# New places for positions, row splits and projections, and queries rearranged by DMA, in a layer of attention between two mixtures of experts

## The edit

The low pieces of a tile are subtracted after the next tile's products; the second half's normalised rows are transposed after two projections; tiles 2 and 3 of `first_rows` go behind the second half's positions; expert 0's rows are split before the low pieces of `w2`, with the gates between; the queries of heads 1 to 15 are copied by SyncE's DMA queue into two buffers; values are read from `vtok`, widened to 32 columns. Keys and queries exchange the order of piece and replica.

```diff
-            qstage = sba("qstage", [P, NT, 4, 2, HD])
-            vtok = sba("vtok", [P, NT, KVH, VW])
+            qstage = [sba(f"qstage{b}", [P, NT, 2, 2, 2 * HD]) for b in range(2)]
+            vtok = sba("vtok", [P, NT, KVH, VP])
...
+            def stage_heads():                       # sync
+                sp.wait_ge(s_rhi, NT)
+                sp.wait_ge(s_rlo, NT)
+                for h in range(1, H):
+                    if h == 2:
+                        sp.wait_ge(s_t, Q0CH)
+                    elif h > 2:
+                        sp.wait_ge(s_t, Q0CH + NCH * (h - 3) + QCH[1] + 1)
+                    for s in range(2):
+                        for r in range(2):
+                            q = qtok[:, :, h, s, :, :].rearrange("p t a d -> p t (a d)")
+                            sp.dma_start(qstage[h % 2][:, :, s, r, :], q).then_inc(s_qstage[h % 2], 16)
             experts(0)
+            stage_heads()
             experts(1)
...
-                def head(h, hh, last):               # gpsimd
-                    for u in range(8):
-                        scale(h, u)
-                        for k in range(4):
-                            if u == STAGE[k] and not last:
-                                stage(h + 1, k // 2, k % 2)
-                        if u == 5 and not last:
-                            pool.wait_ge(s_pv, 2 + 8 * h)
-                            stage_values(h + 1, 1 - hh)
...
+                for h in range(H):
+                    for u in range(8):
+                        scale(h, u)
...
-                for g in range(NG):                  # scalar, attention
-                    layer_norm(1, g)
+                layer_norm(1, 0)
                 for t in range(NT):
                     values(t)
+                    if t == 1:
+                        layer_norm(1, 1)
                     if t >= 1:
                         first_parts(t - 1)
...
-                    first_rows(l, g)                 # tensor, router
+                    first_rows(l, g, range(2) if g == 0 else range(2, NT))
...
-                for g in range(NG):                  # tensor, attention
-                    transposed_chunks(1, g)
+                transposed_chunks(1, 0)
                 for t in range(NT):
+                    if t == 2:
+                        transposed_chunks(1, 1)
...
-                        mm = pe.matmul(o, vst[hh][:, kb, :], pT[u % 2][:, kb * P:(kb + 1) * P], start=(kb == 0), stop=(kb == t))
+                        mm = pe.matmul(o, vtok[:, kb, h // 4, :], pT[u % 2][:, kb * P:(kb + 1) * P], start=(kb == 0), stop=(kb == t))
...
-                split_lo(NE * l, 0)                  # vector, experts
+                split_lo(NE * l, 0, 0)
+                for g in range(NG):
+                    gates(l, g)
                 split_rows(NE * l)
+                split_lo(NE * l, 0, 1)
...
                 for t in range(NT):                  # vector, attention
                     terms(t)
-                    if t >= 1:
-                        second_parts(t - 1)
+                    if t >= 2:
+                        second_parts(t - 2)
+                second_parts(NT - 2)
                 second_parts(NT - 1)
```

More of the change, by code:

```diff
@@ L269, in build @@
             ropa, ropb, roped = ([spare[:, (2 * k + b) * (QW + KW):(2 * k + b + 1) * (QW + KW)] for b in range(2)] for k in range(3))
-            ktok = exps_[:, 0:4, :].rearrange("p b (t k r a d) -> p (b t) k r a d", t=NT // 4, k=2 * KVH, r=2, a=2)
+            ktok = exps_[:, 0:4, :].rearrange("p b (t k a r d) -> p (b t) k a r d", t=NT // 4, k=2 * KVH, a=2, r=2)
             pT = [weightsT[:, b, :] for b in range(2)]
-            vst = [sba(f"vst{b}", [P, NT, VP]) for b in range(2)]
             attT = normed[:, 0:H // 2 * 4 * P].rearrange("p (i j n) -> p i j n", i=H // 2, j=4)
@@ L344, in build @@
         s_kcs = sem("scalar_keys_copied")
-        s_qstage = sem("queries_staged")
-        s_vstage = sem("values_staged")
+        s_qfirst = sem("first_head_staged")
+        s_qstage = [sem(f"queries_staged{b}") for b in range(2)]
         s_att = sem("head_pair_transposed")
@@ L534, in attention @@
                 pool.memset(vtok[:, :, :, HD:VW], 1.0).then_inc(s_att0, 1)
-                for b in range(2):
-                    pool.memset(vst[b][:, :, :], 0.0).then_inc(s_att0, 1)
+                pool.memset(vtok[:, :, :, VW:VP], 0.0).then_inc(s_att0, 1)
                 for t in range(NT):
@@ L543, in attention, with stage_first @@
                     pool.tensor_tensor(roped[t % 2][:, :], ropa[t % 2][:, :], ropb[t % 2][:, :], ALU.add).then_inc(s_roped, 1)
[L545 to L551, removed]
+                def stage_first(half, r):
+                    q = qtok[:, 4 * half:4 * half + 4, 0, :, :, :].rearrange("p t s a d -> p t s (a d)")
+                    pool.tensor_copy(qstage[0][:, 4 * half:4 * half + 4, :, r, :], q).then_inc(s_qfirst, 1)
                 def scale(h, u):
@@ L583, in attention @@
                     for r in range(2):
[L584 to L592, removed]
+                        stage_first(g, r)
+                for h in range(H):
+                    for u in range(8):
+                        scale(h, u)
             scatter(0)
@@ L664, in first_parts @@
                     act.activation(qtok[:, t, :, :, 0, :].bitcast(F32R), r[:, 0:QW].rearrange("p (h s d) -> p h s d", h=H, s=2), ACT.Copy)
-                    act.activation(ktok[:, t, :, :, 0, :].bitcast(F32R), r[:, QW:].rearrange("p (k d) -> p k d", d=HD)[:, :, None, :].to_broadcast([P, 2 * KVH, 2, HD]), ACT.Copy).then_inc(s_rhi, 1)
+                    act.activation(ktok[:, t, :, 0, :, :].bitcast(F32R), r[:, QW:].rearrange("p (k d) -> p k d", d=HD)[:, :, None, :].to_broadcast([P, 2 * KVH, 2, HD]), ACT.Copy).then_inc(s_rhi, 1)
                 def keys(g, kh, s):
@@ L679, in attention @@
                     if t == NT - 1:
-                        act.wait_ge(s_att0, 5)
+                        act.wait_ge(s_att0, 4)
                         for kh in range(KVH // 2):
@@ L814, in router, with first_rows @@
                     mm.then_inc(s_pos, 1)
-                    first_rows(l, g)
-            def first_rows(l, g):
-                for t in range(GT * g, GT * (g + 1)):
+                    first_rows(l, g, range(2) if g == 0 else range(2, NT))
+            def first_rows(l, g, tiles):
+                for t in tiles:
                     pe.wait_ge(s_chosen, NT * l + t + 1)
@@ L890, in keys @@
                         for j in range(GT):
-                            src = ktok[:, GT * g + j, 2 * kh:2 * kh + 2, :, :, :].rearrange("p s r a d -> p (s r a d)")
+                            src = ktok[:, GT * g + j, 2 * kh:2 * kh + 2, :, :, :].rearrange("p s a r d -> p (s a r d)")
                             mm = pe.transpose(pbank(KEY_BANK[g] + kh)[:, j * P:(j + 1) * P], src, ident)
                         mm.then_inc(s_kT, 1)
-                for g in range(NG):
-                    transposed_chunks(1, g)
+                transposed_chunks(1, 0)
                 for t in range(NT):
+                    if t == 2:
+                        transposed_chunks(1, 1)
                     if t % GT == 0:
@@ L913, in attention, with queries @@
                 keys(1)
-                def queries(c, bank):
+                def queries(h, c, bank):
                     for j in range(4):
-                        src = qstage[:, 4 * c + j, :, :, :].rearrange("p k r d -> p (k r d)")
+                        src = qstage[h % 2][:, 4 * c + j, :, :, :].rearrange("p s r d -> p (s r d)")
                         mm = pe.transpose(pbank(bank)[:, j * P:(j + 1) * P], src, ident)
@@ L923, in attention @@
                 pe.wait_ge(s_kcs, 2 * KVH)
-                pe.wait_ge(s_qstage, 4)
+                pe.wait_ge(s_qfirst, 4)
                 for c in range(2):
-                    queries(c, 5 + c)
+                    queries(0, c, 5 + c)
                 def scores(h, hh, u, s):
@@ L965, in next_queries @@
                         pe.wait_ge(s_pt, Q0CH + NCH * h + QCH[qc] + 1)
-                        pe.wait_ge(s_qstage, 4 * h + 4 + 2 * qc + 2)
-                        queries(qc, 5 + QCH[qc] % 2)
+                        pe.wait_ge(s_qstage[(h + 1) % 2], 64 * ((h + 1) // 2 if (h + 1) % 2 == 0 else h // 2 + 1))
+                        queries(h + 1, qc, 5 + QCH[qc] % 2)
                 def values(h, hh, u, last):
@@ L976, in values @@
                         pe.wait_ge(s_attev, h + 1)
-                        pe.wait_ge(s_vstage, h + 1)
                     row = VP * (2 * hh + t // 4)
@@ L1149, in split_rows, with split_lo @@
                     dve.tensor_tensor(dlo[:, :, :], rows, dhi[:, :, :].bitcast(F32), ALU.subtract).then_inc(s_dsplit, 1)
-                def split_lo(n, b):
-                    for j in range(4):
+                def split_lo(n, b, layer=None):
+                    for j in range(4) if layer != 1 else ():
```

(15 more changed lines are left out.)

## The program it belongs to

```python
x = x + 0.5 * ffn(layernorm(x))        # layer 0 of the experts
x = x + attention(layernorm(x))
x = x + 0.5 * ffn(layernorm(x))        # layer 1, the same weights

# ffn: top 2 of 8 experts, at most 320 rows for each expert
probs = softmax(xr @ Wg); gate_vals, expert_idx = top_k(probs, 2)
pos = position of each assignment among those of its expert; kept = pos < 320
h = relu(dispatched @ w1[e])           # 256 -> 1024
expert_out = h @ w2[e]                 # 1024 -> 256, back to the tokens, times the gates

# attention: 16 heads, 4 key heads, two score maps of depth 16 for each head
q = rope(x @ Wq); k = rope(x @ Wk); v = x @ Wv
scores = softmax(causal(q . k / 4))    # for both maps
diff = softmax(causal(scores[0] - lam * scores[1]))
out = rmsnorm(diff @ v) @ Wo
```

## Baseline

| what | value |
|---|---|
| device time, median of 3 runs (lowest to highest) | 829.4 us (829.3 to 831.09) |
| the profiled execution: its own time, its span | 832.66 us, 830.8 us |
| busy: TensorE, VectorE, ScalarE, GpSimd | 701.2, 625.2, 483.8, 372.8 us |
| first rotation product to the end of the last low piece | 206.03 to 238.41 us |
| one head in the chain of waits (two like rows) | 327.60 and 351.09 us |
| GpSimd in the heads, waiting for VectorE's reciprocals (L565) | 116.5 us in 110 waits |
| first transposes of expert 1's rows in layer 1 (L835) | 693.55 us |

### Profiler output for the unedited kernel

The page is one execution under the profiler, slowest core; times in us unless marked ns, Lnnn a source line. Parts: engine busy times, 40 slices in busy tenths (PEclk is TensorE's granted clock), DMA queues, the critical chain, the costliest instruction groups (busy, mean ns, idle before and its releaser), DMA issues.

```text
span 830.8 us, 14704 instructions
## 1 busy us (share of the span) xinstructions
PE 701.2 (84%) x4876; PEld 589.7 (71%) x4876; DVE 625.2 (75%) x1551; ACT 483.8 (58%) x1132; POOL 372.8 (45%) x602
## 2 busy tenths in 40 slices
PE   5589999945748999999999999999995768999991
PEld 4389999943336766667667766667675648999991
DVE  5755675636978999999999999999995765675653
ACT  2244564511277787888888878888873224554540
POOL 1622113213536766666666666666650172123121
PEclk9989999975987999999999999999998679999996
DMA  9876648940000000000000000000000027644205
GB/s 204 295 251 223 210 134 247 272 156 1 0 1 0 2 2 1 2 1 1 1 1 2 1 2 1 1 2 1 2 2 0 1 93 230 207 133 171 104 11 164
DMA packets 47805, 65.02 MB, mean 78 GB/s; under 512 B 4230, under 2 KB 41098, under 8 KB 47744
## 3 DMA queue, kind: packets, MB, share of 16 engines
q1 hardware_dynamic: 43904, 55.95, 22.2%
q0 software_dynamic: 3840, 8.32, 2.8%
HBM read 47.53 MB, written 18.91 MB: 80 GB/s over the span
## 4 chain that ended last, share of the span: by engine, by line
PE 56%; DVE 17%; ACT 11%; issue 9%; DMA 4%; POOL 2%; SPq 1%; POOLq 0%; DVEq 0%
PE ps L981 9%; ACT exps_ L705 8%; PE ps L942 6%; DVE nmax L1251 6%; PE ps L867 5%; PE ps L866 5%; PE ps L868 5%; PE ps L956 5%; PE ps L848 4%; PE ps L850 4%; PE ps L849 4%; DVE exps_ L1271 2%; POOL dispatched L495 2%; PE ps L821 2%; ACT weightsT L719 2%
## 5 line engine op out<-in xcount | busy, mean ns | idle before, releaser
L705 ACT ACTIVATE exps_<-ps,nmax 128x1024 f32<-128x1024 f32 (+7 forms) x256 | 191.1, 747 | 47.6 <-DVE nmax L1251 46.3
L1251 DVE TENSOR_REDUCE nmax<-ps 128x1 f32<-128x1024 f32 (+7 forms) x256 | 190.7, 745 | 33.4 <-PE ps L943 33.4
L565 POOL TENSOR_SCALAR exps_<-exps_,zlam,zrec 128x1024 f32<-128x1024 f32 (+7 forms) x128 | 120.5, 941 | 119.4 <-DVE zrec L1257 117.5
L942 PE MATMUL ps<-kst,qst 128*128 128x512 f32 (+3 forms) x384 | 130.7, 405 | 24.6 <-ACT exps_ L705 23.6
L981 PE MATMUL ps<-weightsT,vst 128*32 128x128 f32 x1152 | 150.2, 276 | 0.0
L515 POOL DMA_INDIRECT xpert_rows_by_assignment<-ysb,place x48 | 51.0, 1062 | 184.3 <-ACT ysb L640 168.3
L1164 DVE SCALAR_TENSOR_TENSOR hlo<-ps,hhi 128x320 fp32r<-128x320 f32 x128 | 62.9, 492 | 93.5 <-ACT hhi L632 93.5
L981 PEld LDWEIGHTS ps<-weightsT,vst 128*32 128x32 f32 x1152 | 115.8, 110 | 20.4 <-issue 11.1
L866 PE MATMUL ps<-w2hi,hhi 128*128 128x256 f32 x384 | 108.6, 283 | 0.0
L868 PE MATMUL ps<-w2hi,hlo 128*128 128x256 f32 x384 | 107.4, 280 | 0.0
L867 PE MATMUL ps<-w2lo,hhi 128*128 128x256 f32 x384 | 107.3, 279 | 0.0
(11 more groups left out here) (146 smaller groups left out, 1276.1 us busy)
## 6 DMA issues: line engine op xcount, KB each, us to landing
w1raw<-in_L_ffn_w SPq DMA_DIRECT2D x16, 1024.0 KB, 5.4
w2raw<-in_L_ffn_w SPq DMA_DIRECT2D x16, 1024.0 KB, 8.5
dispatched<-zeros SPq DMA_DIRECT2D x2, 2570.0 KB, 20.2
dsp<-dispatched SPq DMA_DIRECT2D x16, 257.0 KB, 5.3
rows<-xpert_rows_by_assignment SPq DMA_DIRECT2D x16, 256.0 KB, 5.2
dsp<-dispatched SPq DMA_DIRECT2D x16, 128.5 KB, 5.2
xpert_rows_by_assignment<-zeros SPq DMA_DIRECT2D x1, 2048.0 KB, 9.6
x<-in_L_attn_x SPq DMA_DIRECT2D x2, 512.0 KB, 5.0
```

Source lines behind the costliest of these rows:

```text
L565: pool.tensor_scalar(e1, e1, zlam[:, b:b + 1], zrec[:, b, 1:2], ALU.mult, ALU.mult).then_inc(s_scaled, 1)
L705: act.activation(ex[u % UB][s][:, 0:n], score_region(u, s)[:, 0:n], ACT.Exp, bias=nmax[:, u % UB, s:s + 1], scale=1.0, accum_out=zsum[:, u ...
L942: pe.matmul(o[:, a:b], q, keys, start=True, stop=(b < n))
L1251: dve.tensor_reduce(nmax[:, u % UB, s:s + 1], score_region(u, s)[:, 0:n], AX_X, ALU.max, negate=True).then_inc(s_nm, 1)
```

## Measured

New time over old: 0.992, so faster.

| | before | after |
|---|---|---|
| device time, median of 4 runs each (lowest to highest) | 830.25 us (829.3 to 831.12) | 823.62 us (823.32 to 825.13) |
| ratio, 95% interval | | 0.992 (0.990 to 0.9939) |
| profiled execution: its time, its span | 832.66, 830.8 us | 825.13, 823.1 us |
| busy (same execution): VectorE, GpSimd | 625.2, 372.8 us | 612.2, 334.3 us |

What follows compares the result with a forecast made beforehand. The prediction took VectorE to bound the rotation stage ahead of the heads, where the largest effect was expected. From 829.4 us, minus 11 there, 0 in the heads and plus 3 at the experts gave about 821 us, range 813 to 827.

Steps and rivals of the forecast that it cites:

- 11 had been forecast: Rotation stage ahead of the heads: steady tiles, earlier first product and first two tiles, less the tail, sum to minus 11 us.
- The steady tile at 2.75 us, 6 us saved: Rotation stage: a token tile costs about 2.75 instead of 4.0 us, 1.25 us less over five intervals, 6 us.
- The first product 4 us nearer: Rotation stage's start: of VectorE's 5.70 us idle before its first product, 4 us come back.
- The reserve made for ScalarE's square root: Rotation stage's start: not all 5.70 us return, because the second half's square root stands behind tile 1's values.
- Another 2 us from the first two tiles: Rotation stage, first two tiles: another 2 us saved.
- The tail gives back 1 us: Rotation stage's end: 1 us of the saving is lost.
- The heads gain nothing: Heads: GpSimd has slack, waiting for VectorE's reciprocals, so its vanished copies are off the path; counted as 0.
- Plus 3 us at the experts, 1.5 in each layer: Experts' start: TensorE idles 7 to 9 instead of 2.5 us before expert 1's transposes; 1.5 us per layer, 3 together.
- The way to slower: Heads: query pieces at 97 ns per packet take 25 us per head, transposes wait, about 847 us; slower has chance 0.09.

## Review

### Why the prediction was right, and which of its steps were not

Forecast were 821 us and a range of 813 to 827 us; measured were 823.62 us, 6.6 us less than before where 8.4 had been summed. The main cause is the one forecast: in the rotation stage ahead of the heads, VectorE's low-piece subtractions (each value less its high piece) and GpSimd's addition of the rotation products blocked each other, and holding the subtractions back one tile takes them apart. That edit alone gave a ratio of 0.9915 (0.9891 to 0.994), as much as the whole change with 0.992. With only GpSimd made to wait for the subtractions, the key subtraction fell from 1.75 to 0.42 us, so it is the meeting that cost. That kernel was no faster, at 834.63 us in one run against a median of 833.77 us: VectorE then waited 0.97 us for the high pieces of each tile, and a tile still took 3.72 us. The Trainium skill, "SBUF — State Buffer", section "Who interferes with whom", says that a VectorE instruction with two SBUF inputs contends with a GpSimd instruction that reads SBUF, and that the order of issue decides who blocks. The traces agree that the two contend: the key subtraction took 1.75 against 0.42 us where the addition had started first, at 218.47 against 218.92 us, and the heads' subtraction took 1.38 against 1.22 us, where the recorded starts are too close to tell the order.

That the sum came so near is partly luck. In the traces the rotation stage gave 8.1 us where 11 had been forecast, and the heads gave 2.9 us where nothing had been; the rest became 3.3 us longer, near the 3 us charged, but in part in stretches that no edit explains, such as the output projection's 1.1 us.

Step by step:

- *The steady tile at 2.75 us, 6 us saved.* Right: 2.82 us on average, and tile 2's first product to tile 7's took 14.1 instead of 20.0 us.
- *The first product 4 us nearer, because projections no longer wait for the second half.* Right: 12.8 us after the first half's normalised rows, against 16.9 us. The reserve made for ScalarE's square root was right too: VectorE waited 1.97 us for it, against 0.27 us before. Projections moved alone gave 2.9 us (ratio 0.9965).
- *Another 2 us from the first two tiles.* This step failed; the prediction gave no working for it. From tile 0's first product to tile 2's took 7.3 us, against 6.6 us before. TensorE now idles about 1.9 us and then 0.95 us around the moved transposes and projects tile 2 at the lower clock (granted clock 0.50, which is 1.2 of 2.4 GHz), four products in 3.78 us against 1.98 us before, while VectorE waits 3.79 us. The two edits are in each other's way here: with the subtractions held back alone this stretch fell to 4.9 us, and with the projections moved alone it stayed at 6.6 us, as tile 0's subtractions filled the wait. So the stage gave 8.1 us and not 11.
- *The tail gives back 1 us.* Right: 5.1 us instead of 4.0 us from the last product to the last low piece.
- *The heads gain nothing, GpSimd's copies being off the path.* The removal of the copies alone gave 0.9993 (0.9976 to 1.001), which fits but leaves room for 2 us. The reason given was incomplete: a copy stands right ahead of GpSimd's mask and so brings it together with VectorE's subtraction; one of the two is then lengthened, and a head takes 23.5 us when it is the subtraction and 23.3 us when it is not. The traces of the heads are 2.8 us shorter in the whole change, from the first weighted values to the squares after the last head, but also with the subtractions alone, where the copies stayed.
- *Plus 3 us at the experts, 1.5 in each layer, for TensorE waiting at expert 1 and resuming at the lower clock.* The mechanism held in layer 1 and the split was wrong. There the idle grew from 2.17 to 6.50 us, where 7 to 9 us had been forecast; the six transposes behind it took 1.54 instead of 0.87 us (granted clock 0.50 instead of 1.00); and from them to the load of the combined rows that stands in the chain of waits it took 126.8 against 124.4 us. In layer 0 that stretch took 126.0 against 126.4 us, nothing of that kind, and instead one scatter issue took 2.71 us where two had taken 1.50 us each. Alone, this part of the change cost 1.2 us (ratio 1.0014, 1.0001 to 1.0026); the kernel after without it had a ratio of 0.9882 (0.9848 to 0.9916), about 3 us better than the whole, with intervals that overlap a little.
- *The way to slower, if a packet of 128 bytes took 97 ns and not the queue's mean of 67 ns.* It did not come: a packet took 15 ns, and a head's four copies landed in 3.7 us each at the median. The mean of the queue before was that of packets ten times as long, and no price for short ones. The 847 us named for this way do not follow from its terms either: 15 heads at 25 instead of 23.5 us add 22 us to 821, which is about 844 us. The Trainium skill, "DMA: Bandwidth & Descriptors", section "Why small descriptors are slow (HBM only)", says that transfers from SBUF to SBUF do not suffer the penalty of small pieces. The trace agrees in part, as both buffers lie in SBUF and the time of a packet fell from 67 to 15 ns; for each ns of an engine the short packets still moved 8 bytes, against 19 in the queue before.

The four parts measured alone add up, by their ratios, to about -9.4 us (-7.1, -2.9, -0.6, +1.2), more than the -6.6 us of the whole, which was timed in another series than they. Part is shared gain: subtractions alone shorten the rotation stage by 7.1 us and projections alone by 3.0, both together by 8.1. The rest lies within the intervals.

### What to carry to other kernels

Where two engines show longer rows whenever they overlap, look for the same instruction run alone in the same trace: the price of the meeting is the difference, and here moving one of them beside work that reads PSUM recovered it. Two edits that each gain alone can undo part of each other: look at what filled a wait before you move it away. An engine that is started earlier but still waits for the same arrival gains nothing, and if it is TensorE, the longer idle can be paid again in clock behind the arrival, as the 6.50 us here were. Price a new DMA pattern by rows of its own piece size and memories, not by a queue's mean.

### What the runs showed of the hardware

- VectorE and GpSimd block each other both ways when they work on SBUF: GpSimd's addition of 1.55 us took 1.91 us beside VectorE's subtractions, a subtraction of 0.42 us took 1.75 us behind the addition, and the mask of 0.30 us took 1.35 us beside a subtraction that kept its 1.22 us.
- GpSimd's issue of an indirect DMA can be held up too: 2.71 instead of 0.97 us, in two kernels, while VectorE subtracts from SBUF to SBUF; it ended about 0.9 us after the last of VectorE's four subtractions. In the kernel before, three issues beside such subtractions took 1.01, 1.50 and 1.50 us.
- TensorE's granted clock after an idle is not the same each time: after 2.50 and 2.52 us of idle, in two kernels alike in that stretch, the six transposes took 0.87 and 1.45 us (granted clock 1.00 and 0.55), and the output projection's sixteen products took 3.57 to 4.72 us (0.98 to 0.75) across kernels in which nothing there had changed.
- Packets of 128 bytes from SBUF to SBUF took 15 ns each on the SyncE queue, 62,400 of them over 16 engines, where this queue's packets of 1,274 bytes on average had taken 67 ns.
